# A decoder block over eight batches: the loop over the middle iterations written out

**Profiler page.** The page is one execution under the profiler, slowest core; times in us unless marked ns, Lnnn a source line. Parts: engine busy times, 40 slices in busy tenths (PEclk is TensorE's granted clock), DMA queues, the critical chain, the costliest instruction groups (busy, mean ns, idle before and its releaser), DMA issues. The chain is left out here.

```text
span 1088.7 us, 19740 instructions
## 1 busy us (share of the span) xinstructions
PE 909.0 (83%) x6786; PEld 623.3 (57%) x6786; DVE 745.9 (69%) x1539; ACT 706.3 (65%) x1495; POOL 378.7 (35%) x306
## 2 busy tenths in 40 slices
PE   5755899689987999698986989878996999878836
PEld 3544477456764577455774567544773567644412
DVE  3887397866778577865878567884678677784254
ACT  2564267864888478854888458873778558774645
POOL 7245303740346104640246203650046403551010
PEclk9876799989997999789998999989998999989668
DMA  8355231201231121201222022311212002320000
GB/s 285 96 178 166 96 98 41 53 27 49 61 89 40 41 69 50 78 2 52 61 72 56 2 66 47 88 40 52 61 50 78 30 4 59 88 69 11 1 0 20
DMA packets 30837, 68.75 MB, mean 63 GB/s; under 512 B 5888, under 2 KB 10496, under 8 KB 30592
## 3 DMA queue, kind: packets, MB, share of 16 engines
q1 hardware_dynamic: 30720, 67.29, 21.5%
HBM read 62.56 MB, written 4.72 MB: 62 GB/s over the span
## 5 line engine op out<-in xcount | busy, mean ns | idle before, releaser
L695 PE MATMUL psM<-xT,winT 128*128 128x256 f32 (+1 forms) x1152 | 275.4, 395 | 25.0 <-issue 10.3
L695 PEld LDWEIGHTS psM<-xT,winT 128*128 128x128 f32 (+1 forms) x1152 | 218.2, 194 | 71.6 <-issue 21.5
L1445 POOL TENSOR_TENSOR lring<-lring,tokc 128x1024 f32<-128x1024 f32 x64 | 134.2, 2097 | 335.9 <-ACT tokc L1293 239.1
L1343 ACT ACTIVATE prob<-psR,nb 128x128 f32<-128x128 f32 (+1 forms) x256 | 104.7, 428 | 37.6 <-DVE nb L1204 27.8
L810 PE MATMUL psM<-woutT,gs 128*128 128x512 f32 x256 | 115.2, 603 | 0.6 <-DVE wmean L929 0.6
L960 DVE TENSOR_TENSOR lring<-lring,gramd 128x1024 f32<-128x1024 f32 x64 | 86.4, 1352 | 16.5 <-ACT lring L1327 16.1
L733 PE MATMUL psM<-xbd,lring 128*64 128x32 f32 x2048 | 78.2, 230 | 22.6 <-DVE lring L960 16.5
L949 DVE SCALAR_TENSOR_TENSOR xs<-psM,vec,xs 128x255 f32<-128x255 f32 (+2 forms) x192 | 82.2, 475 | 20.0 <-ACT xs L1263 17.4
L733 PEld LDWEIGHTS psM<-xbd,lring 128*64 128x64 f32 x2048 | 74.4, 147 | 29.4 <-issue 20.6
L1327 ACT ACTIVATE lring<-lring 128x1024 f32<-128x1024 f32 x64 | 67.0, 1059 | 26.3 <-DVE lring L1062 25.6
L810 PEld LDWEIGHTS psM<-woutT,gs 128*128 128x128 f32 x256 | 48.7, 193 | 56.5 <-issue 54.8
(11 more groups left out here) (179 smaller groups left out, 1788.9 us busy)
## 6 DMA issues: line engine op xcount, KB each, us to landing
lring<-cum_rows SPq DMA_DIRECT2D x128, 256.0 KB, 4.5
x_in<-in_x_dram SPq DMA_DIRECT2D x8, 512.0 KB, 3.9
winT<-in_winT_dram SPq DMA_DIRECT2D x8, 512.0 KB, 8.5
cx<-in_ctx_dram SPq DMA_DIRECT2D x8, 512.0 KB, 4.6
kq<-in_ctxT_dram SPq DMA_DIRECT2D x8, 512.0 KB, 5.0
out_dram<-ot SPq DMA_DIRECT2D x16, 256.0 KB, 4.0
hb<-in_w1T_dram SPq DMA_DIRECT2D x8, 256.0 KB, 6.1
att<-in_w1T_dram SPq DMA_DIRECT2D x8, 256.0 KB, 7.0
```

The lines of the kernel that those rows point to most:

```text
L695: ins = pe.matmul(ps[0:n, T * j:T * j + T], winT[:, k, c0:c0 + n], xT[:, k, :], start=(k == 0), stop=(k == KH - 1))
L1343: i = a_.activation(prob[:, h % 2, P * t:P * t + P * (t + 1)], ps[:, P * t:P * t + P * (t + 1)], ACT.Exp, bias=nb[:, h, t:t + 1], scale=1. ...
L1445: g_.tensor_tensor(t, t, tokc[:, a, HG * g:HG * g + HG].unsqueeze(2).to_broadcast([P, HG, CH]), ALU.subtract).then_inc(diff_ready.sem, 1)
```

**Old kernel.**

- time, median of 3 runs: 1084.12 us (1082.44 to 1087.99)
- profiled execution, own time: 1090.44 us
- its span: 1088.7 us, 19740 instructions
- PE busy: 909.0 us (83%)
- DVE busy: 745.9 us (69%)
- ACT busy: 706.3 us (65%)
- POOL busy: 378.7 us (35%)
- granted TensorE clock, mean: 0.912 of full speed
- instruction queues (q8, q14): 61 packets with 1.00 MB, 56 packets with 0.46 MB

**Computes.**

```python
x = x + mixer(layernorm(x))      # in_proj, causal conv, 64-head state-space scan in 64-token chunks, gate, norm, out_proj, own residual
x = x + attention(layernorm(x), ctx, ctx)   # causal, 16 heads of 32, 256 x 256 scores
x = x + ffn(layernorm(x))        # w1 and w2 as sign(w)*mean|w|, activations rounded to 8-bit steps, gelu, inner 2048
```

**Change tried.** The loop is replaced by straight code for all iterations from -1 to 9. The lists of steps stay the same: iterations 3 to 6 used the list of iterations 1, 2 and 7 already. With a constant index, the values of the waits are constants.

```diff
         def pipeline(eng, order, mixer, rest, late, **chains):
 
-            for i in range(-1, STEADY):
+            for i in range(-1, B + 2):
                 run_steps(eng, order, mixer, rest, i, chains, late)
-            with eng.Fori(STEADY, B - 1) as i:
-                run_steps(eng, order, mixer, rest, i, chains)
-            for i in range(B - 1, B + 2):
-                run_steps(eng, order, mixer, rest, i, chains)
```

**Forecast.** In iterations 3 to 6 the chain of hand-overs between engines, led by TensorE, was taken to bound the time. Removing three jumps back saves 18.2 us: 1084.1 - 18.2 = 1066 us, between 1059 and 1075.

**Effect.** Run time went down by 1.0%.

| | before | after |
|---|---|---|
| time, median of 4 runs each | 1083.28 us (1080.2 to 1087.99) | 1073.04 us (1070.28 to 1073.99) |
| ratio | | 0.9898, 95% interval 0.9856 to 0.9939 |
| profiled execution, own time and span | 1090.44 us, 1088.7 us | 1073.85 us, 1071.9 us |
| instructions | 19740 | 18626 |
| mean granted TensorE clock | 0.912 | 0.920 |

The kernel is about 1% faster: 10.2 us by these medians.

The account below looks back on a forecast made before the run.

Parts of the forecast that it names:

- The jump back is the cost, and waits for values that are computed from a register cost nothing that shows: Iterations 3 to 6: each of three jumps back costs about 6.0 us; register-valued waits inside a pass cost nothing that shows.
- TensorE stands for its instruction stream; the jumps of the other engines are passed on by the pipeline and make up the rest of some 6 us: At the first back edge TensorE stands 3.41 us for instructions; other engines' jumps, passed on, would make up about 6.0 us.
- Written out, an iteration takes 120.75 us, so 18.2 us are saved: Three stretches with a back edge, 127.0, 126.4 and 127.0 us, fall to 120.75 us each, saving 18.2 us.
- The saving read from one profile holds for the timed runs: The 18.2 us from the profile's store-to-store stretches, all on the path, come off the time: 1084.1 to 1066 us.
- TensorE's clock might stay low once the pauses are gone: Clock at 0.92 or below adds 5.8 us in each of six iterations, giving 1101 us; slower by over 0.5%: 0.04.

**Why the prediction held in its direction and overshot in its size.**

The main cause, shown: writing the loop out is faster because TensorE no longer jumps back at moments when data loads are running. Before the change it stood for 3.41, 3.14 and 3.79 us at the three jumps with nothing to wait for but its instructions, and the 16 matmuls behind each pause then ran at a lower granted clock (0.68 on average) and took 5.40 us in place of 3.62 us. That is 15.7 us. The length of an iteration can be read as the stretch from one batch's store of its cumulative sums to the next batch's, and the three stretches that held the jumps lost 15.9 us together. With TensorE alone written out and the other four engines still looping, the kernel took 1069.98 us, against 1072.1 us with all written out and 1084.98 us with all looping.

Point by point:

- *The jump back is the cost, and waits for values that are computed from a register cost nothing that shows.* Right. With two iterations written into each pass of the loop, so that one jump is left, the stretch with the jump took 125.9 us and its neighbours, which wait for register values as before, 121.8 and 120.8 us.
- *TensorE stands for its instruction stream; the jumps of the other engines are passed on by the pipeline and make up the rest of some 6 us.* The first half is right, the second is the step that was wrong in kind. The rest is TensorE's own: 1.78 us of lower clock behind each pause. The other engines' jumps cost nothing by being waited for: VectorE's pause of 2.63 us was there in full when TensorE alone was written out.
- *What was not seen: how long TensorE stands depends on data loads.* VectorE's jump delays its reading of a batch's input x, and with it the next 1.3 MB that SyncE moves (the next x, an output store, the turned context), into TensorE's pause. With TensorE alone looping, the DMA engines were idle in the pauses, these were 2.90, 1.40 and 2.05 us, the clock stayed up, and the kernel took 1075.7 us, against 1084.98 us with all looping. With TensorE and VectorE looping it took 1085.81 us, with pauses of 3.91, 3.74 and 5.37 us, against 1082.69 us with all looping, measured beside it. With all five looping but x loaded later, so that no load ran at TensorE's jump, it took 1073.47 us, against the same 1082.69 us, with pauses of 0.88 to 1.69 us. So most of what the change gains is also had with every loop kept. The pauses fit a fetch of code: with TensorE looping, an instruction queue moves 61 packets of 16 KB, with one jump left 57, and with TensorE written out 54, although the looped program holds three iterations less of its code. So a jump back makes TensorE fetch its code again by DMA, and loads in flight hold that up.
- *Written out, an iteration takes 120.75 us, so 18.2 us are saved.* This term of the sum was mis-sized: the former loop's stretches came to 121.8, 121.2 and 121.5 us, which leaves 15.9 of the 18.2 us. Stretches without a jump range from 120.3 to 122.8 us over the traces; the three that the prediction read happened to lie within 0.1 us of each other.
- *The saving read from one profile holds for the timed runs.* It didn't: they gained 10.2 us, and 12.9 us when measured again. The profiled execution of the kernel before had taken 1090.44 us, more than any of its timed runs (1079.47 to 1088.16 us), while that of the kernel after, 1073.85 us, lay within its own (1070.28 to 1073.99 us). Since the pauses hang on when loads happen to run, the jumps may have been dearer than usual in the execution that was profiled; that is argued, not shown, because no other execution of the kernel before was traced. Part of the excess lies elsewhere: outside the six stretches, in straight code that both kernels share, that execution took 346.0 us, and the two profiled ones of the changed kernel 344.7 and 339.3 us. But the first two of these differ by 1.3 us alone, so that hardly enters into the 16.8 us between their spans. Where the difference arose stays open.
- *TensorE's clock might stay low once the pauses are gone (a way to 1101 us that was given little chance).* The reverse: the granted clock fell behind the pauses (0.68 over the matmuls there), and its mean over the kernel rose from 0.912 to 0.920 without them. It falls elsewhere too: stretches without a jump have 0.93 to 0.97.

The Trainium skill, "Runtime: NRT & Kernel Launch", section "Instruction fetch mechanics", says that instructions are streamed in 16 KiB blocks through a DMA queue of the sequencer's own, and that a taken branch whose target lies outside the blocks held makes the engine wait for a fetch. The 7 more packets of 16 KB and the pauses of 0.88 to 5.37 us agree. It calls this one reason to unroll fully; in this kernel that holds for TensorE alone, since the other four could keep their loops at 1069.98 us.

**What to carry to other kernels.**

Read a loop's cost by the distance between equal events in straight and in looped iterations, and then ask which engine's jump lies on the path: unrolling that one alone may be enough. Then look at what the DMA engines do at the jump. Here 1.3 MB issued from about 4 us ahead of it made TensorE's pauses 3.1 to 5.4 us in place of 0.9 to 2.9 us, and the longer pauses were paid for again in clock behind them (5.40 us in place of 3.62 us for 16 matmuls). Moving the load away from the jump brought about as much (0.9891 of the time before) as taking all the jumps out (0.9883 and 0.9898). When a forecast is summed from one profile, hold the profiled execution's own time against its timed runs first.

**What the runs showed of the hardware.**

- A jump back to code that had run some 120 us earlier (240 us in one kernel) cost TensorE 0.88 to 2.90 us while the DMA engines were idle (0.03 busy at most), and 3.14 to 5.37 us where they were 0.22 to 0.69 busy in the pause.
- After each of the six jumps with a pause of 0.88 to 2.90 us the granted clock stayed at its upper level; after each of the seven with a pause of 3.14 to 5.37 us it was 0.57 to 0.68 over the 16 matmuls that followed.
- VectorE's own jump cost it about 2.4 us (2.30 to 2.65 us over five traces), whether TensorE's pauses were short, long or gone.
